# Attention sums gathered through HBM instead of TensorE transposes, row maxima split on VectorE alone, and the first two batches' loads and spills in another order

### What does this kernel compute?

```python
x = x + layernorm(attention(layernorm(x)))     # x: 8 batches x 512 tokens x 128 channels, float32
x = x + layernorm(ffn(layernorm(x)))

# attention: 16 heads of 8 channels
q = x @ W_q; k = x @ W_k; v = x @ W_v
latent = (k + v) @ W_down_kv                   # 32 wide
k_rec, v_rec = latent @ W_up_k, latent @ W_up_v
scores = q_h @ k_rec_h.T / sqrt(128) * exp(-0.01 * abs(t_q - t_k))
out = softmax(scores) @ v_rec_h                # heads side by side, then
out @ W_o
# ffn: 384 wide, integer weights / 127
(silu(x @ wg.T) * (x @ wu.T)) @ wd.T
```

### What was edited?

The sums of a group go from `o_sb` to an HBM tensor (`heads_out`), and all four groups come back as 128 rows by channel, once for sums and once for denominators (`heads_in`); the ones in `v_op` are now eight columns, so that a denominator comes back for each channel. VectorE takes one reciprocal and one product of 128 x 512. The jobs `oT` and `aT` are gone and the jobs after them stand in later slots. VectorE makes all three parts of the maxima. The spill tensor has two halves. In the phases before the first attention the loads and spills stand in another order, the first normalisation runs on VectorE, and an exponential of ScalarE stands earlier.

```diff
-ATT = ((3.5, "maxT", 1), (11.5, "maxT", 2), (19.5, "maxT", 3), (9, "oT", 0), (18, "oT", 1), (26, "oT", 2))
-POST = ((2, "oT", 3), (4, "aT", 0), (5, "y", 0), (13, "x1T", 0), (15, "gate", 0), (16, "gate", 1), (17, "up", 0),
-        (19, "gate", 2), (21, "up", 1), (23, "up", 2),
+ATT = ((3.5, "maxT", 1), (11.5, "maxT", 2), (19.5, "maxT", 3))
+POST = ((7, "y", 0), (16, "x1T", 0), (17, "gate", 0), (18, "gate", 1), (19, "up", 0),
+        (20, "gate", 2), (21, "up", 1), (23, "up", 2),
...
-        spill = nc.dram_tensor("qk_rows", (4, ROWS, H * S), BF16, kind="Internal").ap()
+        spill = nc.dram_tensor("qk_rows", (2, 4, ROWS, H * S), BF16, kind="Internal").ap()
+        o_rows = nc.dram_tensor("o_rows", (NG * P, S), F32, kind="Internal").ap()
...
+            def heads_out(k):
+
+                wait_alone(sp, "sp", o_copied, NG * p + k)
+                if k and post:
+                    wait_alone(sp, "sp", o_moved, 16 * DMAS_O * p)
+                g = (k - 1) % NG
+                sp.dma_start(o_rows[P * g:P * g + P, :], o_sb[:]).then_inc(o_written, 16)
+
+            def heads_in():
+
+                wait_alone(sp, "sp", o_written, 16 * NG * p)
+                if not isinstance(p, int) or p > 1:
+                    wait_alone(sp, "sp", job_done, job_number(p - 1, "y"))
+                for c in range(DMAS_O):
+                    src = o_rows.rearrange("(i r) s -> i r s", r=32)[:, HD * c:HD * c + HD, :]
+                    sp.dma_start(heads_t[:, c, :], src).then_inc(o_moved, 16)
...
+            if isinstance(p, int) and p == -2:
+                x_load(1)
+                parts_out(0)
+                parts_out(1)
+                return
+            if isinstance(p, int) and p == -1:
+                for half in range(2):
+                    wait_alone(sp, "sp", spilled[half], 16 * DMAS_OUT)
+                group_in(0)
+                group_in(1)
+                parts_out(0)
+                parts_out(1)
+                maxima_in(4)
+                group_in(2)
+                group_in(3)
+                return
+            if pre:
+                x_load(j)
+            if post:
+                heads_out(0)
             if load:
...
                 group_in(0)
-                group_in(1)
+            if post:
+                heads_in()
             if att:
                 maxima_in(1)
             if load:
-                group_in(2)
+                group_in(1)
             if post:
...
+                residual_load()
             if att:
+                heads_out(1)
                 maxima_in(2)
             if load:
+                group_in(2)
                 group_in(3)
             if pre:
-                for g in range(NG):
-                    wait_alone(sp, "sp", operands_in[g], 16 * DMAS_IN * (p + 2))
                 parts_out(0)
             if att:
+                heads_out(2)
                 maxima_in(3)
...
+            def norm_first():
+
+                dve.wait_ge(root_ready[0], j + 1)
+                for t in range(T):
+                    ins = nc.vector.tensor_scalar(xn[:, t, :], x_in[:, t, :], moments[0][:, t, 0:1],
+                                                  rstd[0][:, t:t + 1], ALU.subtract, ALU.mult)
+                ins.then_inc(normed[0], 2)
...
                     nc.vector.tensor_scalar(neg_max[:, 0, :], raw, -1.0, None, ALU.mult).then_inc(neg1_ready, 1)
-                    dve.wait_ge(neg1_ready, mg + 1)
+                    wait_alone(dve, "dve", neg1_ready, mg + 1)
+                    nc.vector.scalar_tensor_tensor(out=neg_max[:, 1, :], in0=raw, scalar=-1.0, in1=neg_max[:, 0, :],
+                                                   op0=ALU.mult, op1=ALU.subtract).then_inc(neg2_ready, 1)
                     nc.vector.scalar_tensor_tensor(out=max_rest[:], in0=raw, scalar=-1.0, in1=neg_max[:, 0, :],
                                                    op0=ALU.mult, op1=ALU.subtract).then_inc(job_read, 1)
+                    wait_alone(dve, "dve", job_read, job_number(p, kind, i))
+                    nc.vector.tensor_tensor(neg_max[:, 2, :], max_rest[:], neg_max[:, 1, :],
+                                            ALU.subtract).then_inc(neg3_ready, 1)
...
-                if post and n == 6:
+                if post and n == 5:
+                    wait_alone(dve, "dve", o_moved, 16 * DMAS_O * p)
+                    nc.vector.reciprocal(heads_t[:, 1], heads_t[:, 1]).then_inc(den_ready, 1)
+                    wait_alone(dve, "dve", den_ready, p)
+                    nc.vector.tensor_tensor(attn_t, heads_t[:, 0], heads_t[:, 1], ALU.mult).then_inc(attn_ready, 1)
+                if post and n == 8:
                     dve.wait_ge(job_read, job_number(p, "y"))
                     norm_sums(yn, 1)
...
-                for kind, i in jobs_of(p, n - .5):
-                    mg = NG * p + i
-
-                    wait_alone(pool, "pool", job_read, job_number(p, kind, i))
-                    nc.gpsimd.tensor_copy(neg_max[:, 1, :], max_rest[:]).then_inc(neg2_ready, 1)
-                    pool.wait_ge(neg2_ready, mg + 1)
-                    nc.gpsimd.tensor_tensor(neg_max[:, 2, :], max_rest[:], neg_max[:, 1, :],
-                                            ALU.subtract).then_inc(neg3_ready, 1)
...
-                nc.gpsimd.memset(v_op[i][:, :, :, HD:HD + 1], 1.0).then_inc(v_set, 1)
+                nc.gpsimd.memset(v_op[i][:, :, :, HD:2 * HD], 1.0).then_inc(v_set, 1)
```

More of the change, by code:

```diff
@@ L55 @@
 NEXT = ((1, "v", 0), (27.5, "maxT", 4))
-ATT = ((3.5, "maxT", 1), (11.5, "maxT", 2), (19.5, "maxT", 3), (9, "oT", 0), (18, "oT", 1), (26, "oT", 2))
-POST = ((2, "oT", 3), (4, "aT", 0), (5, "y", 0), (13, "x1T", 0), (15, "gate", 0), (16, "gate", 1), (17, "up", 0),
-        (19, "gate", 2), (21, "up", 1), (23, "up", 2),
+ATT = ((3.5, "maxT", 1), (11.5, "maxT", 2), (19.5, "maxT", 3))
+POST = ((7, "y", 0), (16, "x1T", 0), (17, "gate", 0), (18, "gate", 1), (19, "up", 0),
+        (20, "gate", 2), (21, "up", 1), (23, "up", 2),
         (24, "down", 0), (25, "down", 1), (27, "down", 2), (29, "down", 3))
-SPLIT_STEPS = ((("form", 0), 10), (("cast", 0, 0), 11), (("rest", 0), 12), (("form", 1), 13), (("cast", 0, 1), 14),
-               (("third", 0), 15), (("cast", 1, 0), 17), (("rest", 1), 18), (("cast", 1, 1), 19), (("third", 1), 21))
+SPLIT_STEPS = ((("form", 0), 10), (("cast", 0, 0), 11), (("rest", 0), 13), (("form", 1), 14), (("cast", 0, 1), 15),
+               (("third", 0), 16), (("cast", 1, 0), 18), (("rest", 1), 19), (("cast", 1, 1), 20), (("third", 1), 22))
 SPLIT_STEPS_0 = ((("form", 0), 9), (("rest", 0), 11), (("form", 1), 12), (("third", 0), 13),
@@ L155, in sandwich @@
         o_sb = sb("o_sb", [P, S])
-        attn = sb("attn", [P, T, D])
+        heads_t = sb("heads_t", [P, 2, S])
         yn = sb("yn", [P, T, D])
@@ L161, in sandwich @@
         th = sb("th", [P, 2, S])
-        attn_t = th[:, 0]
+        attn_t = heads_t[:, 0]
         hid = sb("hid", [P, J, S])
@@ L167, in sandwich @@
         max_rest = sb("max_rest", [HG * T, P])
-        den = sb("den", [P, T, HG])
         stats = [sb(f"stats{i}", [P, T, 6]) for i in range(4)]
@@ L181, in sandwich @@
         wq_sb = sb("wq_sb", [P, D])
-        wq_raw = attn[:, 0, :]
+        wq_raw = heads_t[:, 0, 0:D]
         wo_sb = sb("wo_sb", [P, D])
@@ L228, in sandwich @@
         den_ready = sem("den_ready")
+        o_written, o_moved, attn_ready = sem("o_written"), sem("o_moved"), sem("attn_ready")
         passed = {e: sem(f"passed_{e}") for e in ("sp", "dve", "pool")}
@@ L254, in sandwich @@
         DMAS_MAX = 6
+        DMAS_O = 2
         block = ctx.enter_context(nc.Block())
@@ L317, in parts_out @@
                             src = parts[:, part:part + 1, form, :].broadcast_to([P, n, S])
-                        dst = spill[form, row:row + n * HD].rearrange("(n d) (h t) -> (d h) n t", n=n, h=H)
+                        dst = spill[par, form, row:row + n * HD].rearrange("(n d) (h t) -> (d h) n t", n=n, h=H)
                         sp.dma_start(dst, src).then_inc(spilled[half], 16)
@@ L326, in group_in, with x_load @@
                         first = (PAIRS * e + 2 * g) * S
-                        src = spill[2 * half:2 * half + 2, :, first:first + 2 * S].rearrange("f r x -> r f x")
+                        src = spill[nxt, 2 * half:2 * half + 2, :, first:first + 2 * S].rearrange("f r x -> r f x")
                         sp.dma_start(op[side(e, ROWS), :, 2 * g:2 * g + 2, :].rearrange("p f h t -> p f (h t)"),
                                      src).then_inc(operands_in[g], 16)
-            if pre and not (isinstance(p, int) and p == -2):
-                wait_alone(sp, "sp", job_done, job_number(p - 1, "xT"))
-                sp.dma_start(x_in[:], batch_of(x_tiles, j)).then_inc(x_loaded, 16)
+            def x_load(b):
+                wait_alone(sp, "sp", job_done, job_number(b - 3, "xT"))
+                sp.dma_start(x_in[:], batch_of(x_tiles, b)).then_inc(x_loaded, 16)
@@ new lines, in residual_load @@
```

(50 more changed lines are left out.)

### What did one profiled run look like?

The page is one execution under the profiler, slowest core; times in us unless marked ns, Lnnn a source line. Parts: engine busy times, 40 slices in busy tenths (PEclk is TensorE's granted clock), DMA queues, the critical chain, the costliest instruction groups (busy, mean ns, idle before and its releaser), DMA issues.

```text
span 680.9 us, 13451 instructions
## 1 busy us (share of the span) xinstructions
PE 547.9 (80%) x4048; PEld 231.8 (34%) x4048; DVE 522.6 (77%) x1751; ACT 359.3 (53%) x444; POOL 336.5 (49%) x356
## 2 busy tenths in 40 slices
PE   3246888789898879987996979987998899889825
PEld 1121332343243324432343424442344234333322
DVE  1438888997699859987796859997698889997334
ACT  2321365665555646554654646564655475647611
POOL 6020237046936496366926397357924541464241
PEclk9995698997899979998897989999898899989958
DMA  3685425360425333350426324360425220000000
GB/s 80 200 185 186 111 50 177 92 132 8 141 96 127 64 99 122 96 111 2 141 97 126 65 49 141 103 133 3 141 97 121 53 49 3 24 13 2 16 16 16
DMA packets 55502, 59.39 MB, mean 87 GB/s; under 512 B 7753, under 2 KB 42697, under 8 KB 55433
## 3 DMA queue, kind: packets, MB, share of 16 engines
q1 hardware_dynamic: 54872, 56.69, 32.0%
q0 software_dynamic: 560, 1.84, 0.9%
HBM read 30.26 MB, written 27.26 MB: 84 GB/s over the span
## 4 chain that ended last, share of the span: by engine, by line
PE 47%; DVE 24%; issue 10%; POOL 7%; ACT 4%; SPq 3%; DMA 2%; DVEq 1%; POOLq 0%; ACTq 0%
PE o_acc L457 12%; DVE max_junk L715 12%; PE rowscore L447 10%; PE work L519 5%; PE work L482 3%; PE work L523 3%; DVE stats L677 3%; PE score L413 3%; PE work L498 2%; POOL x_res L839 2%; SPq L305 2%; DVE score L705 2%; PE score L433 2%; POOL forms L283 2%; ACT probs L592 2%
## 5 line engine op out<-in xcount | busy, mean ns | idle before, releaser
L715 DVE CUSTOM_DVE_ANT_0 max_junk<-rowscore,fix_row 128x512 bf16<-128x512 f32 x512 | 336.1, 685 | 59.7 <-PE rowscore L447 56.1
L592 ACT ACTIVATE probs<-score 128x1024 f32<-128x1024 f32 x256 | 262.1, 1024 | 216.0 <-PE score L433 215.1
L447 PE MATMUL rowscore<-k_op,q_op 48*128 48x512 bf16 x512 | 157.8, 414 | 44.2 <-DVE row_max L715 41.1
L457 PE MATMUL o_acc<-probs,v_op 128*32 128x512 f32 x960 | 137.0, 645 | 0.0
L705 DVE TENSOR_TENSOR score<-score,fix_key 128x256 f32<-128x256 f32 x256 | 109.3, 427 | 19.8 <-PE score L422 19.6
L833 POOL TENSOR_TENSOR rstd<-rstd,minus_half 128x4 f32<-128x4 f32 x32 | 33.1, 1034 | 169.5 <-DVE rstd L698 169.4
L447 PEld LDWEIGHTS rowscore<-k_op,q_op 48*128 48x128 bf16 x512 | 39.1, 94 | 209.4 <-DVE row_max L715 145.3
L413 PE MATMUL score<-q_op,k_op 51*128 51x256 bf16 (+2 forms) x384 | 65.0, 290 | 23.1 <-DMA q_op<-neg_max 18.8
L859 POOL CAST neg_max<-max_rest 16x128 bf16<-16x128 f32 x32 | 9.0, 281 | 130.5 <-DVE max_rest L738 130.5
L422 PE MATMUL score<-q_op,k_op 48*128 48x128 bf16 x512 | 72.9, 226 | 0.0
L433 PE MATMUL score<-q_op,shift_rows 51*128 51x128 bf16 x512 | 66.3, 227 | 7.5 <-DVE score L705 7.5
(11 more groups left out here) (117 smaller groups left out, 650.7 us busy)
## 6 DMA issues: line engine op xcount, KB each, us to landing
qk_rows<-parts SPq DMA_DIRECT2D x32, 384.0 KB, 3.2
q_op<-qk_rows SPq DMA_DIRECT2D x64, 192.0 KB, 3.7
k_op<-qk_rows SPq DMA_DIRECT2D x64, 192.0 KB, 4.7
qk_rows<-parts SPq DMA_DIRECT2D x32, 256.0 KB, 3.2
qk_rows<-parts SPq DMA_DIRECT2D x32, 128.0 KB, 3.0
q_op<-neg_max SPq DMA_DIRECT2D x192, 4.0 KB
x_in<-L_attn_x SPq DMA_DIRECT2D x8, 256.0 KB, 2.7
x_res<-L_attn_x SPq DMA_DIRECT2D x8, 256.0 KB, 4.7
```

What stands on the lines that cost most here:

```text
L447: pe.matmul(rowscore[:, e, :], q_op[batch][rows, FORM_A, h, P * qt:P * qt + P], k_op[batch][rows, KEY_A, h, :], start=True, stop=True).the ...
L457: mm = pe.matmul(o_acc[32 * i:32 * i + 32, :], v_op[par][:, kt, g * HG + i, :], probs[:, (n + i // 2) % 4, i % 2, :], start=kt == 0, stop= ...
L592: nc.scalar.activation(probs[:, n % 4], score[:, n % 2], ACT.Exp, scale=SCORE_SCALE).then_inc(exp_done, 1)
L715: nc.vector.tensor_tensor_reduce(out=max_junk[:, e, :], in0=rowscore[:, e, :], in1=fix_row[:, first:first + S], scale=1.0, scalar=-3.0e38, ...
```

### What were the times without the change?

| | before |
|---|---|
| median of 3 runs | 695.35 us |
| the profiled execution | 682.67 us, span 680.9 us, mean granted TensorE clock 0.919 |
| TensorE matmul busy | 547.9 us (80%) |
| VectorE busy | 522.6 us (77%) |
| ScalarE busy | 359.3 us (53%) |
| GpSimd busy | 336.5 us (49%) |
| 310 to 385 us: TensorE, VectorE, GpSimd busy | 63.92, 60.01, 45.11 us |
| 610 to 681 us: TensorE, VectorE, GpSimd busy | 46.63, 33.11, 23.15 us |

### What was expected?

The path alternates between TensorE and VectorE, about 64 and 60 of 75 us busy. Middle phases -19, start about 11 sooner, last phase +8: -22 from 695, about 668 us given the profiled 683; 8 in 10 between 644 and 690.

### Faster or slower?

New time over old: 1.0687, so slower.

| | before | changed |
|---|---|---|
| median of 4 runs | 692.24 us | 731.48 us (729.23 to 739.13) |
| ratio | | 1.0687, 95% interval 1.0527 to 1.0848 |
| the profiled execution | 682.67 us | 739.13 us |
| its mean granted TensorE clock | 0.919 | 0.847 |

The changed kernel is slower by some 39 us between the medians. The profiled execution of before (682.67 us) is about as quick as its quickest run (682.25) and that of the changed kernel is its longest, so the traces lie 56 us apart; sums are therefore taken from the medians of runs, and the traces tell where the time sits.

What follows compares the result with a forecast made beforehand.

Steps and rivals of the forecast that it cites:

- The lump: VectorE, each middle phase: reciprocal of 512 elements, about 3 us, or 4, plus product 0.7: about 4 us, TensorE mostly standing still.
- closing a hole: Middle phases: TensorE's 4 us wait for maxima rows; making their parts on VectorE should close about 3.5 us.
- the two added operations: VectorE, middle phases: two more short operations for each of four maxima, 4 x 0.56 = 2.2 us per phase.
- batch 1's earlier input: Start: input asked for earlier and normalised on VectorE, so the first scores come about 11 us sooner.
- The removed transposes: TensorE, middle phases: five jobs of about 0.63 us go, about 3.1 us per phase, mostly on the path.
- the four small pairs of reciprocal and product: VectorE, middle phases: the small pairs of den and attn go, saving 4 x 0.55 = 2.2 us per phase.
- The last phase: Between first transpose and product with W_o: a write, a read and the long reciprocal replace 2.6 us, about +8 us.
- The way to a slower kernel that it held to be the strongest: Heads return after slot 5, VectorE stops 4 us more per phase, reciprocal over 4 us: 700 us; no separate chance given.

### Why was the prediction wrong?

The forecast was 668 us, 644 to 690, with 0.62 for faster; the time was 731.48. The sum had a gain of 22 us, and the kernel became some 39 us slower.

**The main cause is the long reciprocal.** One VectorE instruction of 3.35 us in each of eight phases (a phase is one batch's 32 slots), in the middle of the work that feeds TensorE, costs about 31 us: with a multiplication of 0.42 us in its place the changed kernel took 700.36 us, and added alone to the kernel before it made 692.1 us into 723.94. VectorE's own time is 8 x 3.35 = 26.8 us, and none of it went into the 12 to 15 us per phase in which VectorE is idle: where it was added, its slot grew by 3.5 us. The likely reason, seen in the traces and not tested by itself, is that this idle time lies in short pieces (in the kernel before, 30 waits for row scores of 1.1 us in the mean from 225 to 535 us), and that TensorE can be only two row scores ahead, one in each of their two PSUM banks. While VectorE was in the reciprocal and the product TensorE was busy 0.39 of 4.70 us, and the clock granted in the next 5.70 us was 0.50, the 1.2 GHz level, so that a matmul of 0.39 us took 0.60; it was at 0.50 to 0.56 behind all seven reciprocals ahead of the last phase. The Trainium skill, page "TensorE: Matmul & The Clock Gate", section "What's actually happening", says that the lower level is the default and that activity releases it. The trace agrees at this stop, with 1.00 before it and 0.50 behind it; a stretch of 33 us at 0.50 with TensorE busy 31.26 of them, in the first attention phase of the same execution, does not fit that sentence.

**The lump was sized rightly.** The forecast put the reciprocal at 3 to 4 us and the lump with its product at about 4 us per phase, with TensorE standing still for most of it; the trace has 3.35 + 0.69 = 4.04 us. What it left out is what the stop costs behind it, where the clock is at 0.50: for 2.93 us less of VectorE in a phase the kernel got 31 / 8 = 3.9 us back, about 1 us more. It worked from short operations, (256 - 170) / 16 = 5.4 ns per element; between 16 and 512 elements it is (3349 - 256) / 496 = 6.2. The Trainium skill, page "VectorE: DVE Perf Modes", section "First, the fixed hardware budget", gives the reciprocal a repeat count of 8. At the 0.96 GHz of the same page of the Trainium skill, section "Specifications", and with a cycle for each repeat, which the page does not state, this would be, as an estimate, 8 x 512 / 0.96 = 4267 ns, or 4.27 us; the trace has 3.35 us, and the measurement decides. The forecast went wrong mainly in what it set against the lump.

**The step that failed first: closing a hole was counted as a gain.** The sum credited 3.5 us per phase for making the maxima's parts on VectorE, because TensorE waited about 4 us for their landing. That move alone made the kernel before 23 us slower (715.11 us against 692.1). The wait was real and it went, the three slots around it lost 4.3 us, but it was a symptom: GpSimd was busy 29.82 of 31 us around it. Taking the maxima's two short operations (0.28 and 0.42 us) out of its row shortened that row by little (31.2 us before, 29.8 with the move), and VectorE waited 3 to 4 us for GpSimd's gate product a few slots on, where two slots (18 and 19 of the 32) grew by 3.8 us. On top came the two added operations, 703 ns for each maximum instead of the estimated 560, one behind the other on the engine that feeds TensorE; the four slots with a maximum grew by 3.0 us in a phase, where 2.2 were forecast. In the changed kernel, whose jobs stand in later slots, the move cost 12 us: with the maxima back on GpSimd it took 719.79. The hole stayed closed there (7.0 us in the three slots, 11.1 in the kernel before), with the maxima's parts ahead of GpSimd's normalisation: there the new order of the jobs closed it, without the move to VectorE.

**The step that was not seen: a load moved behind two others.** The forecast counted batch 1's earlier input and missed that batch 2's now waits behind 1.5 MB of operands (two groups of 768 KB): it landed 8.2 us after it was asked for, where the shortest such load took 2.6. VectorE takes its sums in order and stood still for 7.26 us. Asked for earlier, the changed kernel took 724.57 us, 7 us less. The gain in front of it was there: the first exponential came 8.6 us earlier in the trace, where 11 were forecast.

**The removed transposes gave less than their time.** The sum had 3.1 us per phase. The slots that lost a transpose became shorter by 0.4 to 0.8 us in three cases (slots 2, 10 and 26 of the 32, that is 1.8 us together), while slots to which jobs were moved, such as 7 and 17, became longer by 0.6 and 0.9. With a short operation for the reciprocal, the input early and the maxima on GpSimd, the rest of the change gains 11.7 us in all (679.39 us against 691.06), the start among it; the traces of that kernel and of a quick execution of the kernel before (682.67 us) show the same mean for the phases 1 to 6, 74.6 us. By the forecast's own terms this rest should have gained about 37 us: 23 for the transposes, 16.5 for the four small pairs of reciprocal and product, 11 at the start, less 5 for the one product, 5 for the last phase without its reciprocal and 3 for the multiplication put in. So some 25 us of the miss lie here, about as much as in the maxima (10 us of gain in the sum after their price, 12 of loss measured). How much of this the moved jobs take back, and how much the product with its place in slot 5, was not separated; that cause stays open.

**The last phase was right:** forecast 8 us more, measured 8.5 between the copy of the sums and the product with W_o. The way to a slower kernel that it held to be the strongest, sums that come back from HBM after slot 5, did not happen in the middle phases; there the reciprocal waited under 1 us in all.

So the loss of about 39 us is the reciprocal's 31, the maxima's 12 and the late input's 7, less a gain of about 12.

### What carries over to other kernels?

Here an instruction of 3 us on an engine that hands another its next piece every 0.7 us cost its whole length and the slower clock behind it, however idle the engine looked in the mean. What no run tried, and what suggests itself, is to cut it into pieces of a slot's size, or to divide fewer elements (the change made eight copies of each denominator and divided them all, 512 elements in a partition where the four short reciprocals had 64). Before a wait is counted as a gain, see whether the engine that ends it is busy without a gap; if it is, taking a little work off it may only move the wait to its next result, as here, while another order of the work may close it. When a load is moved ahead in a queue, look at what then stands behind it, and who needs that.

### What had not been expected of the hardware

Behind the long reciprocals the clock was at its lower level: the matmul of row scores took 0.60 us against 0.39, in the changed kernel at 160 and at 238 us, and in the kernel with the reciprocal added at 234 us. With the reciprocal replaced by 0.42 us, the same place still had 0.50 in three of seven phases. In the first attention phase of one execution the clock stayed at 0.50 for 33 us while TensorE was busy 31.26 of them; in the same 33 us of the kernel without the reciprocal it was 0.93, and neither had run a long reciprocal by then. What set the one or the other there stays open. A reciprocal on VectorE took 6.2 ns more for each element of a partition, between 16 elements (256 ns) and 512 (3349 ns), where a multiplication of the same 512 took 422 ns.
